# Graph attention loop on one core: a ring of four buffers for the carried sums, stores one group later, and the copy of probabilities, the weighting and the sums one group further apart

## The chip, the cores and the metric

The kernel runs on one core of one Trainium2 chip. The metric is the device time of one execution in microseconds. The engines are named as the profile names them: PE is TensorE's matmuls and PEld its weight loads, DVE is VectorE, ACT is ScalarE, POOL is GpSimd, and SP is the engine that here only issues DMAs. L1626 is line 1626 of the kernel before.

## The reference

A graph of 12,500 nodes with 128 features and 200,000 edges, sorted by destination, goes through two layers. Layer 0 is an equivariant convolution over the edges. Layer 1, which the change touches, is attention over incoming edges and a feed-forward block:

```python
q = (x @ Wq).reshape(n, H, D); k = (x @ Wk).reshape(n, H, D); v = (x @ Wv).reshape(n, H, D)
scores = jnp.einsum('ehd,ehd->eh', q[row], k[col]) / math.sqrt(D)   # row: source, col: destination
smax = segment_max(scores, col); exp = jnp.exp(scores - smax[col]); ssum = segment_sum(exp, col)
alpha = exp / (ssum[col] + 1e-08)
out = segment_sum(v[row] * alpha[..., None], col)                   # loops (i, i) are added to the edges
x1 = _layernorm(x + out.reshape(n, C) @ Wo + bo, g1, b1)
return _layernorm(x1 + gelu(x1 @ Wf1 + bf1) @ Wf2 + bf2, g2, b2)    # and one more _layernorm(x + ...) after it
```

## The kernel before

The sorted edges are cut into 1664 tiles of 128 edges. `prepare`, `edge_convolution` and `finish_convolution` do layer 0; `edge_attention` does layer 1 and the last norms, and it alone is changed.

`edge_attention` works in 416 groups of four tiles (QT = 4). Four groups make a half (104 of them), which shares one transposition of the scores and one pass of maxima. Sixteen groups make an iteration (U = 16, 26 of them). The first nine iterations are written out, the next sixteen are one hardware loop (`Fori`), and the last is written out again. Each engine has its own program with the same numbering: step (i, u) of an engine is what it does at group u of iteration i. The engines are tied together only by semaphores. What stands inside a step is in a fixed order, and an engine never goes past an instruction that waits. q is u % 4.

What the steps do for group j = 16 i + u, by engine:

- POOL gathers the rows of queries and values of the sources (`e_qv`, four indirect DMAs, L1446). It waits for `weighted`, which says that the buffer of the group eight before has been used.
- PE: `distance_t(j+1)` (L1910) and, after `spread_keys(j)` (L1932, one-hot matrix times the keys of the destinations), `distance(j+1)` (L1919). ACT turns both distances into one-hot matrices (L1471, L1480) through one shared PSUM bank.
- DVE: `scores(j)` (L1648 product, L1653 reduction). At q = 3 PE transposes the scores of the half (L2080), DVE does `maxima` (L1662 to L1672) and ACT the exponential (L1600).
- PE `back` transposes the probabilities at q = 0 of the next half (L1941, L1942), ACT `copy_back` puts them into `e_rhs` (L1489), DVE `weigh` multiplies the values by them (L1636; two of the half's four in step q = 0 and two in q = 1).
- PE `sums` of group j - 4 (L1953): one-hot matrix times the weighted rows, into two PSUM banks.
- DVE `add` of group j - 5 (L1626): four dependent additions that carry the running sums of a destination from tile to tile, from bank and tile before into `e_out`, a buffer of two groups. ACT `store` of group j - 6 sends it to DRAM (L1496), 288 KB a group. `add` waits (`stored`) until the store of two groups before has landed.

In DVE's step the order is: the first two additions, a weighting (q = 0 and 1), the other two, the second weighting, scores, at q = 3 the maxima, and `more`. In ACT's step: both one-hot matrices, copy (q = 0), store, `more`, at q = 3 the exponential. In PE's step: `distance_t`, keys, `distance`, `back` (q = 0), `sums`, at q = 3 the transposition of the scores, `more`.

`more(i, u)` of every engine holds parts of two other jobs that are folded into the loop, laid over the 16 steps by hand. The chain (`chain_take`, `chain_max`, `chain_sum`, `chain_carry`, names h_) carries destinations whose edges span tiles of different rows, 64 rows an iteration. The chunks (names f_, 25 of four blocks of 128 nodes) join the sums, apply Wo, the norms and the feed-forward block, and each passes through five iterations after its own. SP's `more` loads what they read and writes the result. After the last iteration a `tail` runs `more` alone for seven more iterations.

Of the kernel before, what the change touches and what calls it, by code (L numbers as in the profile page):

```python
# [1117 lines left out]
def edge_attention(nc, g, a, out_rows):  # L1118


    with ExitStack() as ctx:
# [5 lines left out]
        LAST = 9  # L1127
        idx = sb("e_idx", [P, 2, HALF], I32)
# [16 lines left out]
        out = sb("e_out", [P, 2, QT, W1])  # L1145
# [32 lines left out]
        pre = [sb(f"f_pre{i}", [P, CH, C]) for i in range(3)]  # L1178
# [4 lines left out]
        y2 = sb("f_y2", [P, CH, C])  # L1183
# [28 lines left out]
        stored = [sem(f"e_stored{i}") for i in range(2)]  # L1212
# [107 lines left out]
        def _(sp):  # L1320
# [36 lines left out]
            def more(i, u):  # L1357
                if u == 12:
# [11 lines left out]
                if u == 8:  # L1370
                    c, there = chunk(i, 1)
                    if there:
                        until(sp, normed[0], 4 * c - 3, passed)
                        for k, base in enumerate(numbers(c, 2, NP - P)):
                            sp.dma_start(x1_bo[:, k, :], g.x1s[bass.ds(base, P), 0:C]).then_inc(x1_bo_in, 16)
                if u == 10:
                    k, there = chain_part(i, 1)
                    if there:
                        until(sp, max_ok, k, passed)
                        sp.dma_start(follow[:, :], g.keep[bass.ds(k * CS, CS)].unsqueeze(0).broadcast_to([HEADS, CS])  # L1380
                                     ).then_inc(follow_in, 16)
                if u == 0:
                    c, there = chunk(i, 4)
                    if there:
                        until(sp, normed[2], 5 * c - 3, passed)
                        for k, base in enumerate(numbers(c, 2, NP - P)):
                            sp.dma_start(x1_b2[:, k, :], g.x1s[bass.ds(base, P), C:2 * C]).then_inc(x1_b2_in, 16)
                if u == 5:
                    c, there = chunk(i, 5)
                    if there:  # L1390
                        until(sp, res_ok, c + 1, passed)
                        for k, base in enumerate(numbers(c, 2, NP - P)):
                            sp.dma_start(out_rows[bass.ds(base, P), :], res[:, k, :]).then_inc(written, 16)
# [22 lines left out]
        def _(gp):  # L1416
            def more(i, u):
                if u == 11:
# [6 lines left out]
                if u == 12:  # L1425
                    k, there = chain_part(i, 1)
                    if there:
                        for b in range(2):
                            until(gp, stored[b], 16 * (U // 2) * (k + 1), passed)
# [35 lines left out]
        def _(act):  # L1465
# [52 lines left out]
            def more(i, u):  # L1518
                if u == 2:
# [4 lines left out]
                if u == 1:  # L1524
                    c, there = chunk(i, 5)
                    if there:
                        until(act, written, 16 * CH * c)
                        scaled(2, res, pre[2], c, res_ok)
                    c, there = chunk(i, 4)
                    if there:  # L1530
                        root(1, c, 4 * c + 3)
                if u == 3:
# [4 lines left out]
                if u == 5:  # L1537
# [4 lines left out]
                    if there:  # L1542
                        until(act, rstd_ok[2], c)
                        scaled(1, y2, pre[1], c, y2_ok)
                if u == 6:
# [5 lines left out]
                if u == 8:  # L1551
# [4 lines left out]
                if u == 9:  # L1556
# [28 lines left out]
            def step(i, u):  # L1585
# [5 lines left out]
                if not early(i, u, 4) and q == 0:  # L1591
                    copy_back(*ahead(i, u, -4))
# [601 lines left out]
```

## Time and profile before

| | us |
|---|---|
| median of 3 runs (lowest, highest) | 5255.83 (5252.14, 5256.3) |
| the profiled execution: its time | 5256.75 |
| its span, first to last instruction | 5255.0 |
| PE, DVE, ACT, POOL busy | 4099.4, 3945.8, 2180.7, 3471.6 |
| mean granted TensorE clock | 0.818 |
| the same in layer 0, 200 to 2300 us | 0.89 |

Layer 0 ends at about 2566 us of the span; `edge_attention` takes the rest, with its last exponential at 5123 us and the tail behind it. "Idle before" in a row of the profile is the time in which the engine did nothing just ahead of that instruction, with what ended it. "Issue" there means that the engine waited for nothing that the profile shows. The granted clock has two levels, 1.0 (2.4 GHz) and 0.5 (1.2 GHz); a stretch with both shows a mean.

### The profile page before, as it was taken

The numbers are of one execution on the slowest core, as the hardware profiler recorded it, in microseconds if no ns is written. First come the engines' busy times: TensorE is split into PE (matmuls) and PEld (weight loads), VectorE is DVE, ScalarE is ACT, GpSimd is POOL, SyncE is SP. The second block draws the span as 40 slices with busy tenths as digits, with TensorE's granted clock in tenths as the row PEclk, the third lists the DMA queues.
The fourth block names the chain that finished last, engine by engine and source line by source line (L and its number), as shares of the span: only waits on it lengthen the run. The fifth ranks groups of instructions, "written<-read, shape, count | busy, mean of one in ns | idle before, by whom it ended". The sixth has DMA issues, their size and how long they took to land.

```text
span 5255.0 us, 102406 instructions
## 1 busy us (share of the span) xinstructions
PE 4099.4 (78%) x18211; PEld 3011.2 (57%) x18211; DVE 3945.8 (75%) x11060; ACT 2180.7 (41%) x4602; POOL 3471.6 (66%) x3523
## 2 busy tenths in 40 slices
PE   4777777777777777767688888888788878878885
PEld 4555555555555555545466666666565656666663
DVE  4788888888888888876467777766777677677775
ACT  3444444444444444433222234444444444444445
POOL 1777777777777777744577777666666666666650
PEclk8888988989898888889777778778777776777787
DMA  5565555555555555557677777766666666666662
GB/s 169 183 205 183 158 161 154 160 158 161 158 161 157 155 154 157 159 160 223 191 214 216 221 211 220 204 188 195 190 189 190 193 188 191 191 195 191 190 191 58
DMA packets 1112144, 945.16 MB, mean 180 GB/s; under 512 B 178854, under 2 KB 1027803, under 8 KB 1111843
## 3 DMA queue, kind: packets, MB, share of 16 engines
q0 software_dynamic: 135824, 334.41, 23.1%
q10 hardware_dynamic: 439440, 341.69, 19.9%
q1 hardware_dynamic: 536579, 266.20, 17.9%
q14 instruction: 254, 2.08, 0.1%
q8 instruction: 47, 0.77, 0.1%
HBM read 530.22 MB, written 411.57 MB: 179 GB/s over the span
## 4 chain that ended last, share of the span: by engine, by line
PE 23%; DVE 12%; DMA 6%; issue 6%; ACT 2%; DVEq 1%; ACTq 1%; POOL 0%; SPq 0%; POOLq 0%
PE e_ps_o L1953 7%; DMA table_sums<-e_out 6%; PE e_ps_k L1932 6%; DVE e_out L1626 4%; PE f_ps_b L1967 2%; PE e_ps_d L1919 2%; PE e_ps_d L1910 2%; DVE e_prod L1648 2%; DVE e_rhs L1636 1%; PE f_ps_b L1961 1%; DVE e_score L1653 1%; PE f_ps_a L1961 1%; PE e_ps_s L2080 1%; DVE f_raw L1687 1%; ACTq L1496 1%
## 5 line engine op out<-in xcount | busy, mean ns | idle before, releaser
L1446 POOL DMA_INDIRECT e_qv<-table_qv,e_idx x1664 | 1646.7, 990 | 819.1 <-issue 462.0
L656 POOL DMA_INDIRECT c_x<-table_f,c_idx x1664 | 1658.4, 997 | 585.3 <-issue 507.7
L815 PE MATMUL c_ps_s<-c_msg,c_hot 128*128 128x256 f32 x3328 | 1000.4, 453 | 489.9 <-DVEq L765 448.4
L815 PEld LDWEIGHTS c_ps_s<-c_msg,c_hot 128*128 128x128 f32 x3328 | 695.7, 219 | 753.6 <-DVE c_out L775 606.3
L1953 PE MATMUL e_ps_o<-e_rhs,e_hot 128*128 128x144 f32 x3328 | 764.9, 382 | 329.7 <-DVE e_rhs L1636 185.8
L1626 DVE SCALAR_TENSOR_TENSOR e_out<-e_out,same_block,e_ps_o 128x144 f32<-128x144 f32 x1664 | 603.5, 363 | 396.7 <-DMA table_sums<-e_out 167.9
L1953 PEld LDWEIGHTS e_ps_o<-e_rhs,e_hot 128*128 128x128 f32 x3328 | 612.3, 253 | 451.7 <-DVE e_out L1626 228.3
L775 DVE SCALAR_TENSOR_TENSOR c_out<-c_out,same_block,c_ps_s 128x256 f32<-128x256 f32 x1664 | 787.9, 473 | 18.9 <-DMA table_sums<-c_out 18.2
L668 ACT ACTIVATE c_hid<-c_ps_h 128x256 f32<-128x256 f32 x416 | 159.8, 384 | 1187.4 <-PE c_ps_h L795 1156.7
L1932 PE MATMUL e_ps_k<-e_keys,e_hot_t 128*128 128x128 f32 x3328 | 622.9, 345 | 0.0
L1932 PEld LDWEIGHTS e_ps_k<-e_keys,e_hot_t 128*128 128x128 f32 x3328 | 529.7, 242 | 131.5 <-issue 131.5
L1471 ACT ACTIVATE e_hot_t<-e_ps_d,one 128x512 f32<-128x512 f32 x416 | 284.3, 683 | 739.6 <-PE e_ps_d L1910 672.1
L675 ACT ACTIVATE c_apart<-column,rel 128x128 f32<-128x128 f32 x1664 | 526.1, 390 | 0.0
L804 PE MATMUL c_ps_w<-w_mix,c_hid 128*128 128x256 f32 x1664 | 490.9, 423 | 0.9 <-ACT c_hid L668 0.9
L738 DVE TENSOR_TENSOR c_vy<-c_x,y 128x384 f32<-128x384 f32 x416 | 232.8, 560 | 327.1 <-DMA c_x<-table_f,c_idx 256.6
L1480 ACT ACTIVATE e_hot<-e_ps_d,one 128x512 f32<-128x512 f32 x416 | 286.0, 687 | 438.9 <-PE e_ps_d L1919 394.2
L1636 DVE TENSOR_TENSOR e_rhs<-e_qv,e_rhs 128x512 f32<-128x512 f32 x416 | 285.2, 686 | 183.4 <-ACT e_rhs L1489 183.3
L804 PEld LDWEIGHTS c_ps_w<-w_mix,c_hid 128*128 128x128 f32 x1664 | 371.9, 224 | 72.3 <-ACT c_hid L668 2.4
L681 ACT ACTIVATE c_hot<-c_apart,one 128x512 f32<-128x512 f32 x416 | 300.3, 722 | 37.2
L795 PE MATMUL c_ps_h<-c_attr,w_hidden 16*128 16x256 f32 x832 | 296.1, 435 | 24.1 <-DMA c_attr<-in_attr 24.1
L1648 DVE TENSOR_TENSOR e_prod<-e_ps_k,e_qv 128x512 f32<-128x512 f32 x416 | 284.6, 684 | 28.9 <-DMA e_qv<-table_qv,e_idx 16.6
L1653 DVE TENSOR_REDUCE e_score<-e_prod 128x32 f32<-128x512 f32 x416 | 285.5, 686 | 15.9
(288 smaller groups left out, 4939.9 us busy)
## 6 DMA issues: line engine op xcount, KB each, us to landing
table_sums<-c_out ACTq DMA_DIRECT2D x416, 512.0 KB
table_sums<-e_out ACTq DMA_DIRECT2D x416, 288.0 KB
e_keys<-table_k SPq DMA_DIRECT2D x1664, 64.0 KB
c_attr<-in_attr SPq DMA_DIRECT2D x1664, 4.0 KB
c_x<-table_f,c_idx POOLq DMA_INDIRECT x1664
e_qv<-table_qv,e_idx POOLq DMA_INDIRECT x1664
table_resets<-reset SPq DMA_DIRECT2D x8, 1664.0 KB
e_reset<-table_resets SPq DMA_DIRECT2D x104, 128.0 KB
```

What stands on the lines that cost most here:

```text
L656: gp.indirect_dma_start(x_src[:, u % 4, k, :], None, g.f0, bass.IndirectOffsetOnAxis(ap=idx[:, h, c:c + 1], axis=0)).then_inc(gathered[u % ...
L675: last = nc.scalar.activation(apart[:, b, k, :], g.column[:, :], ACT.Abs, bias=g.rel[:, bass.ds(j * QT + k, 1)], scale=-1.0)
L775: v.scalar_tensor_tensor(out[:, b, k, :], before, g.same_block[:, bass.ds(j * QT + k, 1)], ps_s[b][k // 2][:, W0 * (k % 2):W0 * (k % 2) + ...
L804: last = nc.tensor.matmul(ps_w[u % 2][:, 2 * pair:2 * pair + 2, :], hid[:, u % 2, P * pair:P * pair + P], g.w_mix[:, :, :], start=True, st ...
L815: last = nc.tensor.matmul(ps_s[u % 2][k // 2][:, W0 * (k % 2):W0 * (k % 2) + W0], hot[:, u % 2, k, :], msg[:, u % 2, k, :], start=True, st ...
L1446: gp.indirect_dma_start(qv[:, h, c, :], None, g.qv, bass.IndirectOffsetOnAxis(ap=idx[:, h, c:c + 1], axis=0)).then_inc(gathered[h][q], 16)
L1626: v.scalar_tensor_tensor(out[:, b, k, :], before, g.same_block[:, bass.ds(j * QT + k, 1)], ps_o[m][:, W1 * (k % 2):W1 * (k % 2) + W1], ALU ...
L1636: v.tensor_tensor(rhs[:, h, ts, 0:C].rearrange("p t (x d) -> p t x d", d=HD), qv[:, h, ts, C:2 * C].rearrange("p t (x d) -> p t x d", d=HD ...
L1648: v.tensor_tensor(prod[:, :, :], ps_k[u % 2][:, :, :], qv[:, h, QT * q:QT * q + QT, 0:C], ALU.mult).then_inc(multiplied, 1)
L1653: v.tensor_reduce(score[:, QT * HEADS * q:QT * HEADS * (q + 1)], prod[:, :, :].rearrange("p t (x d) -> p t x d", d=HD), AX.X, ALU.add).the ...
L1932: last = nc.tensor.matmul(ps_k[u % 2][:, k, :], hot_t[:, u % 2, k, :], keys[:, h, QT * q + k, :], start=True, stop=True)
L1953: last = nc.tensor.matmul(ps_o[m][:, W1 * (k % 2):W1 * (k % 2) + W1], hot[:, h, QT * q + k, :], rhs[:, h, QT * q + k, :], start=True, stop ...
```

## The change

- `e_out` holds four groups instead of two (RING = 4), with a `stored` semaphore for each. `add` of group j waits for the store of group j - 4 instead of j - 2. The room comes from work buffers of the chunks: `f_pre` and `f_y2` go, and the sums before the norms are written over `f_x1_bo` and `f_x1_b2`, so that SP loads these later, behind other semaphores (`z_ok`, `res_ok`).
- `back` and `copy_back` move from q = 0 to q = 1, the weightings from q = 0 and 1 to q = 1 and 2. `sums` goes from four groups behind to six, `add` from five to seven, `store` from six to nine.
- Every part of `more` moves by about two steps, with a few exceptions: on PE the transposition of the chain's rows comes behind half of `ffn_out` at u = 14, and `chain_take` follows at the start of u = 15; on ACT the four GELUs stand at u = 10 and 12 and the exponential of a half between them; on SP the loads of `f_x1_bo`, `h_follow` and of the next chunk stand together at u = 15.

```diff
-        out = sb("e_out", [P, 2, QT, W1])
+        out = sb("e_out", [P, RING, QT, W1])
...
-        pre = [sb(f"f_pre{i}", [P, CH, C]) for i in range(3)]
+        pre1 = sb("f_pre1", [P, CH, C])
...
-        stored = [sem(f"e_stored{i}") for i in range(2)]
+        stored = [sem(f"e_stored{i}") for i in range(RING)]
...
+                if u == 15:
+                    c, there = chunk(i, 1)
+                    if there:
+                        until(sp, z_ok, c, passed)
+                        for k, base in enumerate(numbers(c, 2, NP - P)):
+                            sp.dma_start(x1_bo[:, k, :], g.x1s[bass.ds(base, P), 0:C]).then_inc(x1_bo_in, 16)
+                    k, there = chain_part(i, 1)
+                    if there:
+                        until(sp, max_ok, k, passed)
+                        sp.dma_start(follow[:, :], g.keep[bass.ds(k * CS, CS)].unsqueeze(0).broadcast_to([HEADS, CS])
+                                     ).then_inc(follow_in, 16)
+                if u == 15:
                     c, there = chunk(i, 0)
...
             def store(i, u):
                 j = i * U + u
                 act.wait_ge(added, QT * (j + 1))
-                act.dma_start(table[:, bass.ds(j * QT, QT), :], out[:, u % 2, :, :]).then_inc(stored[u % 2], 16)
+                act.dma_start(table[:, bass.ds(j * QT, QT), :], out[:, u % RING, :, :]
+                              ).then_inc(stored[u % RING], 16)
...
-                if not early(i, u, 4) and q == 0:
-                    copy_back(*ahead(i, u, -4))
-                if not early(i, u, 6):
-                    store(*ahead(i, u, -6))
+                if not early(i, u, 5) and q == 1:
+                    copy_back(*ahead(i, u, -5))
+                if not early(i, u, 9):
+                    store(*ahead(i, u, -9))
...
-                j, b = i * U + u, u % 2
+                j, b = i * U + u, u % RING
                 v.wait_ge(summed, 2 * j + m + 1)
-                if m == 0 and not early(i, u, 2):
-                    v.wait_ge(stored[b], 16 * (U // 2 * i + (u - 2) // 2 + 1))
+                if m == 0 and not early(i, u, RING):
+                    v.wait_ge(stored[b], 16 * (U // RING * i + u // RING))
...
+            def step(i, u):
+                q = u % 4
                 if u == 15:
                     k, there = chain_part(i, 1)
                     if there:
...
                         chain_take(k)
-                if not early(i, u, 5):
-                    add(*ahead(i, u, -5), 0)
-                if q < 2 and not early(i, u, 4):
-
-                    weigh(*ahead(i, u, q - 4))
-                if not early(i, u, 5):
-                    add(*ahead(i, u, -5), 1)
-                if q < 2 and not early(i, u, 4):
-                    weigh(*ahead(i, u, q - 3))
+                if not early(i, u, 7):
+                    add(*ahead(i, u, -7), 0)
+                if q in (1, 2) and not early(i, u, 5):
+
+                    weigh(*ahead(i, u, q - 6))
+                if not early(i, u, 7):
+                    add(*ahead(i, u, -7), 1)
+                if q in (1, 2) and not early(i, u, 5):
+                    weigh(*ahead(i, u, q - 5))
                 scores(i, u)
...
-                if u == 12:
+                if u == 14:
                     c, there = chunk(i, 3)
                     if there:
                         ffn_out(c, CH // 2, CH)
-                if u == 13:
                     k, there = chain_part(i, 1)
                     if there:
                         pe.wait_ge(copied, min(4 * i + 3, 4 * NI) if isinstance(i, int) else 4 * i + 3)
...
-                if not early(i, u, 4):
-                    if q == 0:
-                        back(*ahead(i, u, -4))
-                    sums(*ahead(i, u, -4))
+                if q == 1 and not early(i, u, 5):
+                    back(*ahead(i, u, -5))
+                if not early(i, u, 6):
+                    sums(*ahead(i, u, -6))
```

## Rows read from the trace of the kernel before

**Rows 1.** Windows over the loop, then over a slow and a fast stretch of it.
```profile
core 0: us, PE busy (x) PEld busy (x) DVE busy (x) ACT busy (x) POOL busy (x), PEclk, DMA share, GB/s
...
2700.00:5100.00 2400.00, 1987.19 (x10201) 1499.25 (x10201) 1734.70 (x4585) 985.00 (x1611) 1598.19 (x1616) 0.76 0.70 199
...
4018.00:4038.00 20.00, 18.21 (x73) 13.75 (x73) 15.68 (x48) 6.66 (x12) 12.16 (x13) 0.51 0.56 160
...
4061.00:4104.00 43.00, 36.01 (x227) 27.66 (x227) 30.84 (x84) 18.60 (x29) 29.93 (x31) 0.94 0.72 207
```

**Rows 2.** Waits from 2600 us on: engine, line, releaser, us in total, times, longest.
```profile
POOL e_qv L1446 <- DVE e_rhs L1636: 349.7, 133, 7.9
...
PE e_ps_o L1953 <- DVE e_rhs L1636: 185.8, 103, 4.7
DVE e_rhs L1636 <- ACT e_rhs L1489: 183.3, 86, 4.5
DVE e_out L1626 <- DMA table_sums<-e_out: 167.9, 122, 3.7
...
PE e_ps_o L1953 <- DVE e_out L1626: 136.0, 206, 3.8
...
DVE e_out L1626 <- issue: 89.6, 41, 3.8
...
DVE h_acc L1702 <- PE e_ps_s L2049: 13.0, 9, 6.1
```

**Rows 3.** Timeline where a half ends and the next begins: start, us, engine, instruction.
```profile
4077.11 3.33 PE L1967 MATMUL f_ps_b<-f_wf,f_hid 128*128 128x128 f32 x16
...
4077.84 0.28 DVE L1672 TENSOR_TENSOR e_diff<-e_ps_s,e_top 128x128 f32<-128x128 f32 x1
...
4080.37 0.39 PE L1910 MATMUL e_ps_d<-e_rel,e_row 5*128 5x512 bf16 x1
...
4082.27 0.27 PE L1942 MATMUL e_ps_s<-ident,e_top_end 128*128 128x128 f32 x1
...
4083.28 0.69 DVE L1636 TENSOR_TENSOR e_rhs<-e_qv,e_rhs 128x512 f32<-128x512 f32 x1 [4.39 <-ACT e_rhs L1489]
...
4084.11 1.45 PE L1953 MATMUL e_ps_o<-e_rhs,e_hot 128*128 128x144 f32 x8 [1.57 <-DVE e_rhs L1636]
...
4085.40 1.95 PE L1967 MATMUL f_ps_b<-f_wf,f_hid 128*128 128x128 f32 x16
```

**Rows 4.** Timeline of a store and the additions that wait for it.
```profile
4089.42 0.38 ACTq L1496 DMA_DIRECT2D table_sums<-e_out  x1
...
4092.03 0.39 PE L1910 MATMUL e_ps_d<-e_rel,e_row 5*128 5x512 bf16 x1
...
4093.22 1.86 DVE L1626 SCALAR_TENSOR_TENSOR e_out<-e_out,same_block,e_ps_o 128x144 f32<-128x144 f32 x4 [2.10 <-DMA table_sums<-e_out]
...
4097.16 0.39 PE L1910 MATMUL e_ps_d<-e_rel,e_row 5*128 5x512 bf16 x1
```

**Rows 5.** DVE where an iteration of the hardware loop begins.
```profile
4108.99 0.86 DVE L1626 SCALAR_TENSOR_TENSOR e_out<-e_out,same_block,e_ps_o 128x144 f32<-128x144 f32 x2 [3.70 <-issue]
```

**Rows 6.** PE at the lower clock: sums that waited, then the step behind them.
```profile
4032.57 2.28 PE L1953 MATMUL e_ps_o<-e_rhs,e_hot 128*128 128x144 f32 x8 [1.32 <-DVE e_rhs L1636]
4034.79 0.60 PE L1910 MATMUL e_ps_d<-e_rel,e_row 5*128 5x512 bf16 x1
4035.32 2.08 PE L1932 MATMUL e_ps_k<-e_keys,e_hot_t 128*128 128x128 f32 x8
4037.33 0.60 PE L1919 MATMUL e_ps_d<-e_row,e_rel 5*128 5x128 bf16 x4
```

**Rows 7.** SP's queue: last transfer of a chunk's loads, then the next half's.
```profile
4100.52 0.33 SPq L1369 DMA_DIRECT2D f_self<-table_x1s  x1
4105.06 0.33 SPq L1334 DMA_DIRECT2D e_idx<-table_src  x1
```

**Rows 8.** Groups of instructions by line from 2700 to 5100 us.
```profile
L1446 POOL DMA_INDIRECT e_qv<-table_qv,e_idx x1567 | 1553.5, 991 | 787.0 <-issue 433.4 <-DVE e_rhs L1636 349.4 <-DMA table_sums<-e_out 2.1
...
L1653 DVE TENSOR_REDUCE e_score<-e_prod 128x32 f32<-128x512 f32 x390 | 267.6, 686 | 15.0
```

More of the change, by code:

```diff
@@ L1369, in more @@
                             sp.dma_start(self_s[:, k, :], g.x1s[node, 2 * C:2 * C + HEADS]).then_inc(own_in, 16)
[L1370 to L1393, printed above, removed]
             def step(i, u):
@@ L1518, in more @@
             def more(i, u):
-                if u == 2:
+                if u == 1:
+                    c, there = chunk(i, 2)
+                    if there:
+                        act.wait_ge(acc_turned, c + 1)
+                        until(act, o_ok, c)
+                        nc.scalar.activation(acc_t[:, :, :], ps_a[:, :, :], ACT.Copy).then_inc(acc_t_ok, 1)
+                if u == 3:
+                    c, there = chunk(i, 5)
+                    if there:
+                        until(act, written, 16 * CH * c)
+                        scaled(2, res, x1_b2, c, res_ok)
+                    c, there = chunk(i, 4)
+                    if there:
+                        root(1, c, 4 * c + 3)
+                if u == 4:
                     k, there = chain_part(i, 2)
@@ L1523, in more @@
                         nc.scalar.activation(h_coef[:, :, :], h_coef[:, :, :], ACT.Exp).then_inc(coef_ok, 1)
[L1524 to L1532, printed above, removed]
+                if u == 5:
                     c, there = chunk(i, 1)
@@ L1577, in more @@
                         root(2, c, 5 * c + 4)
-                if u == 15:
-                    c, there = chunk(i, 1)
-                    if there:
-                        act.wait_ge(acc_turned, c + 1)
-                        until(act, o_ok, c)
-                        nc.scalar.activation(acc_t[:, :, :], ps_a[:, :, :], ACT.Copy).then_inc(acc_t_ok, 1)
             def step(i, u):
@@ L1607, in _ @@
             copy_back(NI - 1, U - 4)
-            for u in range(U - 6, U):
+            for u in range(U - 9, U):
                 store(NI - 1, u)
             tail(more)
-            for b in range(2):
-                act.wait_ge(stored[b], 16 * NG // 2)
+            for b in range(RING):
+                act.wait_ge(stored[b], 16 * NG // RING)
         @block.vector
@@ L1890, in _ @@
                 weigh(NI - 1, u)
-            for u in range(U - 5, U):
+            for u in range(U - 7, U):
                 for m in range(2):
@@ L1987, in more @@
                     if there:
+                        gather_parts(c, CH // 2, CH).then_inc(acc_turned, 1)
+                if u == 2:
+                    c, there = chunk(i, 2)
+                    if there:
                         pe.wait_ge(acc_t_ok, c + 1)
@@ L2092, in _ @@
             back(NI - 1, U - 4)
-            for u in range(U - 4, U):
+            for u in range(U - 6, U):
                 sums(NI - 1, u)
```

129 lines of the change are left out of this document (67 added, 62 removed).

## The prediction

> **What bounds the kernel now.** The windows come first [rows 1]. From 2700 to 5100 us, the loop that the change touches, PE is busy 1987 of 2400 us, DVE 1735, POOL 1598 and ACT 985. No engine is full, so the loop is bound by engines that wait for one another. PE's share hangs on its clock, 0.76 here. Within one iteration a stretch at 0.51 has PE busy 18.2 of 20 us, and one at 0.94 has it busy 36.0 of 43. In the first PE sets the pace; in the second there is room on PE, and DVE sets it.
>
> The table of waits comes second, for both engines of that pair [rows 2]. DVE loses 183.3 us in front of the weighting, which waits for ACT's copy of the probabilities, and 167.9 us (122 times) in front of the additions, which wait for a store to land. PE loses 185.8 us in front of the sums, for the weighting, and 136.0 us for the additions. POOL's 349.7 us are idle time of an engine with room: 991 ns and 0.3 us of issue each make 5.2 us a group [rows 8] where a group takes 2400/390 = 6.2 us.
>
> The additions also show 89.6 us of "issue", 41 times, up to 3.8. That looks like stores too, but the timeline says otherwise [rows 5]: a gap of 3.7 us stands once where an iteration of the hardware loop begins. It belongs to the jump back, which stays. I count none of it.
>
> The third view is the timeline where a half ends [rows 3]. The maxima end at 4078.12. PE is at half of `ffn_out` until 4080.44, then needs distances and keys until `back` is out at 4082.54; the copy follows, and at 4083.28 DVE, idle for 4.39 us, starts weighting. PE's sums wait for that. So one chain runs through DVE, ACT, PE, ACT, DVE and PE at every half.
>
> **The change, part by part.** The sum is made against the profiled execution's own 5256.75 us, 0.9 above the median.
>
> *Ring of four.* A store issued at 4089.42 holds additions back until 4093.22 [rows 4]: it lands within 3.8 us, and the additions asked for it 1.7 us after its issue (3.8 less the 2.10 of waiting). Now they ask one step later; the shortest steps are about 5.1 us (4092.03 to 4097.16 on PE) [rows 4]. 1.7 + 5.1 = 6.8 us is above 3.8, so the wait should go whole. What is it worth? Nothing where PE sets the pace, all of it where DVE does. Bounds: 0 and -168. I take half, -84, as the clock of 0.76 means about half of the time at either level.
>
> *Copy and weighting at q = 1.* From the end of the maxima M, DVE does four additions (1.86 [rows 4]), scores (two of 0.686 = 1.37 [rows 8]), and two more additions (0.9), with `more` between. DVE is busy 1735/390 = 4.45 us a group [rows 1]; less additions, weighting (0.69) and scores, 0.53 a group or 2.1 a half is left, most of it in these two steps, and I take 2.4. So it asks for the copy at M + 6.5. The copy needs PE: distance of the first step (M + 2.0, an estimate: ACT's exponential and one-hot matrix come before it), sums (1.45 [rows 3]), then `distance_t` to the end of `back`, 4080.37 to 4082.54 = 2.2, gaps of 0.6, and ACT 0.7 + 0.4: M + 7.4 to 7.9 at the high clock. At the low clock sums take 2.28 and the step's front 4034.79 to 4037.93 = 3.1, `back` 0.7 [rows 6]: about M + 9.7. So the wait is 0.9 to 1.4 us at the high clock and 3.2 at the low one, against 183.3/104 = 1.76 a half now. In the low stretches DVE has slack. I take 1.5: 104 x (1.5 - 1.76) = -27. Bounds: 0.5 (-131) and 3.3 (+160) a half.
>
> *Sums two steps behind.* PE no longer waits for the weighting. Where PE sets the pace that is a gain of its own: 1.32 us in the low stretch [rows 6], which I count for one half in four, 26 x -1.3 = -34. In the other halves it comes with the DVE terms. Bounds: 0 and -186.
>
> *`chain_take` behind `ffn_out`.* This is a new wait. Today DVE waits 13.0 us for the chain's rows in the whole stage [rows 2]. In the new order PE does the last sums of step 14, half of `ffn_out` (16 matmuls, 1.95 or 3.33 us [rows 3]), and three small transpositions (0.5) before DVE may begin step 15. After its last additions DVE has only a weighting and scores (2.1 us) to do, so it waits 0.9 + 1.95 + 0.5 - 2.1 = 1.3 us at least, and up to 3 when PE comes late out of step 13, where the other half of `ffn_out` stands. 26 x 2.1 = +55. Bounds: +34 and +78. Behind DVE stand its additions and scores, and so PE's sums.
>
> *Drain and queues.* The last group leaves two additions' steps and three store steps later: DVE has two more groups to add (2 x 1.86) [rows 4], +4; bounds 0 and +12. SP now issues four loads and `h_follow` more ahead of the load of the next half, about 2.8 us; between the last chunk load and the next half's first there are 4105.06 - 4100.85 = 4.2 us [rows 7]. If that cover is gone, indices come late, but their gathers now start a step later too: 0. POOL starts its gathers one step (about 6 us) later. A half's sixteen take 4 x 5.2 = 21 us of about 25, and their scores come a half later: 0, and +20 if they queue. ACT loads one table more an iteration, at u = 12, and is busy 985 of 2400 us: 0. The jump's 3.7 us stays.
>
> Sum: -84 - 27 - 34 + 55 + 4 = -86, so 5256.75 - 86 = 5170.75; against the median, 5170.
>
> *The clock.* Waits taken off PE make it denser. In the rows the densest stretch has the low level and the looser one the high level [rows 1], so I expect no gift, and the sum holds the clock at 0.76. The Trainium skill (TensorE: Matmul & The Clock Gate, "Part 1: The HAM clock gate") says the opposite: the slow state is the default and activity releases it, so a denser PE would keep 2.4 GHz for more of the time. This trace does not bear it out between those two stretches. By that rule the time is that of rival 2.
>
> **The rivals.**
>
> 1. *DVE sets the pace throughout.* Then the store wait counts whole (-168) and the sums' -34 stays, the copy goes to 0.9 us a half (-89), the chain wait costs 55 and the drain 4: 5256.75 - 232, about 5025. For it: both DVE waits are largest at the high clock. Against it: PE at 18.2 of 20 us in the low stretch.
> 2. *The clock rises.* At the low clock a step of PE without `more` takes about 5.4 us (0.60, 2.08, 0.60, 2.28), at the high one about 3.4. If a mean of 0.84 came out instead of 0.76, 16% of 2560 us, or 410 us, would be done at the high level: 410 x (1 - 3.4/5.4) = 152, half of it on the path: -76 more, about 5095. Against it: [rows 1].
> 3. *The ring's gain is PE's already* (the change does not do what it says). DVE's waits for stores go, and the same time shows up in front of the copy and of `chain_take`; only the sums' term and the drain are left, and some of the chain wait eats it: 5245 to 5265, say 5255. For it: the two engines' waits are of equal size, 350 against 320 us, so each may only hide the other's.
> 4. *Slower.* The copy now stands behind PE's whole step q = 0, with its sums and its `more`, instead of ahead of the sums. If that makes DVE wait the low clock's 3.2 us at every half, 104 x (3.2 - 1.76) = +150, with stores -84, sums -34, chain +55 and drain +4: +91, about 5350. It decides from 1.76 + (84 + 34 - 59)/104 = 2.3 us a half. For it: the walk for the low clock. Against it: in those stretches DVE has time to spare.
>
> **How the numbers follow.** Forecast 5170 with 0.55, its own range 5110 to 5225; rival 1 0.15, rival 2 0.06, rival 3 0.13, rival 4 0.11. The lower end, 5040, leaves out a part of rival 1; the upper, 5285, leaves out most of rival 4: together no more than 0.2. A change within 0.2% (10 us) is not told from none by a measurement of this kernel. Faster: forecast, rivals 1 and 2, and a third of rival 3, 0.80. Within 0.2%: half of rival 3 and a sliver of the forecast's edge, 0.08. Slower: 0.12.
>
> **What would show each step.** Right: no wait of L1626 for a DMA; the wait of PE's sums for the weighting near 0, part of it turned into waits for the additions; DVE's wait for the copy at 130 to 170 us; a new wait of DVE's `h_acc` copy for PE, 35 to 80 us; the gap of 3.7 us at the jump unchanged; clock of the loop 0.74 to 0.78. Wrong: a copy wait above 240 us (rival 4), a clock at or above 0.82 (rival 2), a sum of DVE's waits as large as now (rival 3), or gathers that DVE waits for.

## The result and the profile after

| | before | after |
|---|---|---|
| median (lowest, highest), us | 5256.05 (5252.14, 5256.3), 4 runs | 5218.84 (5215.75, 5223.48), 4 runs |
| span of the profiled execution | 5255.0 | 5217.1 |
| mean granted clock | 0.818 | 0.822 |

The ratio is 0.9932, 95% interval 0.9914 to 0.9949. The change gains 37 us, less than half of the 86 forecast. Lines of the changed kernel stand one or two lower: L1625 is the addition, L1635 the weighting, L1487 the copy, L1952 PE's sums.

The windows over the loop, as in [rows 1], show PE and DVE as full as before and the clock 0.01 higher:

```profile
2700.00:5100.00 2400.00, 1968.58 (x10327) 1520.63 (x10327) 1755.09 (x4672) 1022.82 (x1653) 1568.91 (x1608) 0.77 0.70 200
```

The waits from 2600 us on, which answer to [rows 2] (engine, line, releaser, us in total, times, longest):

```profile
PE e_ps_o L1952 <- DVE e_out L1625: 260.2, 198, 3.8
DVE e_rhs L1635 <- ACT e_rhs L1487: 219.0, 99, 4.8
...
PE e_ps_d L1918 <- ACT e_hot_t L1469: 136.8, 94, 3.1
...
DVE e_fwd L1661 <- PE e_ps_s L2079: 91.4, 103, 2.3
...
DVE h_acc L1701 <- PE e_ps_s L2051: 50.1, 22, 5.6
DVE e_out L1625 <- issue: 48.3, 16, 3.7
...
DVE e_prod L1647 <- PE e_ps_k L1931: 40.9, 43, 2.2
...
DVE e_prod L1647 <- DMA e_qv<-table_qv,e_idx: 25.7, 22, 2.4
```

The waits of the kernel before that these answer to and that were not among its rows:

```profile
PE e_ps_d L1919 <- ACT e_hot_t L1471: 67.9, 63, 2.3
...
DVE e_fwd L1662 <- PE e_ps_s L2080: 57.4, 104, 0.8
...
DVE e_prod L1648 <- PE e_ps_k L1932: 11.6, 14, 1.5
...
DVE e_prod L1648 <- DMA e_qv<-table_qv,e_idx: 3.9, 2, 3.3
```

Read them as a sum. The wait for stores (167.9) is gone. The copy wait rose from 183.3 to 219.0, `h_acc` from 13.0 to 50.1, and the three others, in front of the maxima and of the scores, from 57.4 + 11.6 + 3.9 = 72.9 to 91.4 + 40.9 + 25.7 = 158.0. These waits of DVE were 437.1 us together and are 427.1. On PE the wait for the weighting (185.8) is gone, but that for the additions rose from 136.0 to 260.2 and that for the one-hot matrix from 67.9 to 136.8. So most waits changed their names.

One row of the kernel before needs a second look, the 89.6 us of "issue" in front of the additions, 41 times [rows 2]. Of them 15 gaps of 3.5 to 3.8 us, 54.6 together, stand where the hardware loop turns, one of 1.0 where it is entered, and 25, 34.0 together and none above 2.7, stand in the iterations that are written out. There every such gap ends 2.5 to 4.7 us after the issue of the store that the additions wait for, as the named wait in [rows 4] does (3.8):

```profile
2747.23 0.38 ACTq L1496 DMA_DIRECT2D table_sums<-e_out  x1
...
2750.64 1.63 DVE L1626 SCALAR_TENSOR_TENSOR e_out<-e_out,same_block,e_ps_o 128x144 f32<-128x144 f32 x4 [2.17 <-issue]
```

In the changed kernel one gap of 0.24 us is left outside the loop's turns. So these were waits for stores too, though the profile names none, and DVE lost about 202 us to stores, not 168.

The timeline of the changed kernel from the end of a half to the weighting of the next shows what happens there (start, us, engine, instruction, idle before). It is the half at which the loop turns, one of four in an iteration:

```profile
3954.03 0.28 DVE L1671 TENSOR_TENSOR e_diff<-e_ps_s,e_top 128x128 f32<-128x128 f32 x1
...
3957.37 1.85 DVE L1625 SCALAR_TENSOR_TENSOR e_out<-e_out,same_block,e_ps_o 128x144 f32<-128x144 f32 x4 [3.06 <-issue]
...
3958.28 0.76 PE L1952 MATMUL e_ps_o<-e_rhs,e_hot 128*128 128x144 f32 x4 [2.21 <-DVE e_out L1625]
...
3960.02 2.77 PE L1979 MATMUL f_ps_a<-ident,f_acc 128*128 128x128 f32 x12
...
3962.72 0.56 PE L1909 MATMUL e_ps_d<-e_rel,e_row 5*128 5x512 bf16 x1
...
3964.79 0.27 PE L1941 MATMUL e_ps_s<-ident,e_top_end 128*128 128x128 f32 x1
...
3964.90 0.66 PE L1952 MATMUL e_ps_o<-e_rhs,e_hot 128*128 128x144 f32 x4
3965.40 0.38 ACT L1487 ACTIVATE e_rhs<-e_ps_s 128x256 f32<-128x256 f32 x1
...
3965.81 0.69 DVE L1635 TENSOR_TENSOR e_rhs<-e_qv,e_rhs 128x512 f32<-128x512 f32 x1 [1.69 <-ACT e_rhs L1487]
...
3966.42 0.85 DVE L1625 SCALAR_TENSOR_TENSOR e_out<-e_out,same_block,e_ps_o 128x144 f32<-128x144 f32 x2
3967.20 0.68 DVE L1635 TENSOR_TENSOR e_rhs<-e_qv,e_rhs 128x512 f32<-128x512 f32 x1
...
3967.33 0.76 PE L1952 MATMUL e_ps_o<-e_rhs,e_hot 128*128 128x144 f32 x4 [1.78 <-DVE e_out L1625]
...
3968.02 0.38 PE L1909 MATMUL e_ps_d<-e_rel,e_row 5*128 5x512 bf16 x1
```

The maxima end at 3954.31. DVE stands for the loop's jump (3.06), PE's sums wait 2.21 us for the additions behind it, PE's part of the chunk (L1979) lasts until 3962.79, and only then come the distances, keys and `back`. DVE has waited 1.69 us at the weighting by 3965.81. Its second additions stand behind that weighting, so PE waits 1.78 us in the middle of its sums although their inputs were weighted long ago. PE's next step, which feeds DVE's scores, starts that much later. I call this the circle: a late copy holds DVE, DVE's additions hold PE, and a late PE makes what it owes DVE late. The timeline shows the first two links; the third is an argument.

The other three halves have no jump, and they wait longer:

```profile
3991.60 0.69 DVE L1635 TENSOR_TENSOR e_rhs<-e_qv,e_rhs 128x512 f32<-128x512 f32 x1 [2.62 <-ACT e_rhs L1487]
...
4016.17 0.69 DVE L1635 TENSOR_TENSOR e_rhs<-e_qv,e_rhs 128x512 f32<-128x512 f32 x1 [2.31 <-ACT e_rhs L1487]
...
4038.51 0.39 PE L1918 MATMUL e_ps_d<-e_row,e_rel 5*128 5x128 bf16 x4 [1.47 <-ACT e_hot_t L1469]
...
4040.01 0.69 DVE L1635 TENSOR_TENSOR e_rhs<-e_qv,e_rhs 128x512 f32<-128x512 f32 x1 [2.03 <-ACT e_rhs L1487]
```

The table has the means over the 15 iterations that follow a turn of the loop. M is the end of a half's maxima, and times are us after it. The last column is read from the iteration shown.

| half | DVE asks | copy done | wait | in front of the copy |
|---|---|---|---|---|
| first, with the jump | 10.0 | 11.6 | 1.7 | the jump, PE's wait for additions (2.2), the chunk's transpositions (2.8) |
| second | 7.1 | 9.7 | 2.6 | PE waits 2.8 for a one-hot matrix behind ACT's table loads; clock 0.58 |
| third | 6.3 | 8.5 | 2.2 | one table load ahead of the exponential; clock 0.65 |
| fourth | 5.9 | 7.9 | 2.0 | PE waits 1.5 for a one-hot matrix behind two GELUs and their table load |

In all four PE then waits 1.1 to 1.8 us in the middle of its sums for the second additions.

### The profile page after: what moved, and what is told of

The parts are those of the page before. It is cut to its first block, busy times and chain, and to the rows that moved or that the text cites. A ratio compares the mean times of both kernels' runs of the same rounds, so it can differ in the third digit from the quotient of the medians.

```text
span 5217.1 us, 102544 instructions
## 1 busy us (share of the span) xinstructions
PE 4044.5 (78%) x18211; PEld 3005.5 (58%) x18211; DVE 3939.0 (76%) x11060; ACT 2205.7 (42%) x4623; POOL 3434.6 (66%) x3523
## 4 chain that ended last, share of the span: by engine, by line
PE 24%; issue 8%; DVE 7%; ACT 6%; POOL 3%; ACTq 1%; DMA 1%; DVEq 1%; SPq 0%; POOLq 0%
PE e_ps_o L1952 7%; PE e_ps_k L1931 6%; DVE e_out L1625 3%; POOL e_qv L1444 3%; PE e_ps_d L1918 2%; PE f_ps_b L1966 2%; PE e_ps_d L1909 2%; PE f_ps_b L1960 1%; PE f_ps_a L1979 1%; ACTq L1494 1%; ACT f_hid L1514 1%; ACT e_hot_t L1469 1%; PE f_ps_a L1960 1%; DVE e_prod L1647 1%; DVE e_rhs L1635 1%
## 5 line engine op out<-in xcount | busy, mean ns | idle before, releaser
L1444 POOL DMA_INDIRECT e_qv<-table_qv,e_idx x1664 | 1625.1, 977 | 812.7 <-issue 474.5
L815 PE MATMUL c_ps_s<-c_msg,c_hot 128*128 128x256 f32 x3328 | 986.3, 448 | 496.9 <-DVEq L765 439.2
L1952 PE MATMUL e_ps_o<-e_rhs,e_hot 128*128 128x144 f32 x3328 | 758.7, 380 | 263.1 <-DVE e_out L1625 260.2
L1952 PEld LDWEIGHTS e_ps_o<-e_rhs,e_hot 128*128 128x128 f32 x3328 | 611.5, 253 | 354.2 <-DVE e_out L1625 285.0
L1625 DVE SCALAR_TENSOR_TENSOR e_out<-e_out,same_block,e_ps_o 128x144 f32<-128x144 f32 x1664 | 601.5, 361 | 195.7 <-issue 48.3
L1635 DVE TENSOR_TENSOR e_rhs<-e_qv,e_rhs 128x512 f32<-128x512 f32 x416 | 284.9, 686 | 222.8 <-ACT e_rhs L1487 222.7
L1647 DVE TENSOR_TENSOR e_prod<-e_ps_k,e_qv 128x512 f32<-128x512 f32 x416 | 284.9, 685 | 95.8 <-DMA e_qv<-table_qv,e_idx 45.3
L1918 PE MATMUL e_ps_d<-e_row,e_rel 5*128 5x128 bf16 x1664 | 195.1, 248 | 138.4 <-ACT e_hot_t L1469 138.1
```

Of the source, the lines that this page charges most:

```text
L815: last = nc.tensor.matmul(ps_s[u % 2][k // 2][:, W0 * (k % 2):W0 * (k % 2) + W0], hot[:, u % 2, k, :], msg[:, u % 2, k, :], start=True, st ...
L1444: gp.indirect_dma_start(qv[:, h, c, :], None, g.qv, bass.IndirectOffsetOnAxis(ap=idx[:, h, c:c + 1], axis=0)).then_inc(gathered[h][q], 16)
L1625: v.scalar_tensor_tensor(out[:, b, k, :], before, g.same_block[:, bass.ds(j * QT + k, 1)], ps_o[m][:, W1 * (k % 2):W1 * (k % 2) + W1], ALU ...
L1635: v.tensor_tensor(rhs[:, h, ts, 0:C].rearrange("p t (x d) -> p t x d", d=HD), qv[:, h, ts, C:2 * C].rearrange("p t (x d) -> p t x d", d=HD ...
L1647: v.tensor_tensor(prod[:, :, :], ps_k[u % 2][:, :, :], qv[:, h, QT * q:QT * q + QT, 0:C], ALU.mult).then_inc(multiplied, 1)
L1952: last = nc.tensor.matmul(ps_o[m][:, W1 * (k % 2):W1 * (k % 2) + W1], hot[:, h, QT * q + k, :], rhs[:, h, QT * q + k, :], start=True, stop ...
```

## The experiments

Each was timed in five rounds, against runs of the kernel before on the same chip. A point of the ratio (0.01) is 53 us.

**1. The ring alone**, on the kernel before.

```diff
+        RING = 4
-        out = sb("e_out", [P, 2, QT, W1])
+        out = sb("e_out", [P, RING, QT, W1])
...
-                j, b = i * U + u, u % 2
+                j, b = i * U + u, u % RING
-                if m == 0 and not early(i, u, 2):
-                    v.wait_ge(stored[b], 16 * (U // 2 * i + (u - 2) // 2 + 1))
+                if m == 0 and not early(i, u, RING):
+                    v.wait_ge(stored[b], 16 * (U // RING * i + u // RING))
```

> The kernel before with the ring of four alone: additions wait for the store of four groups before; no lag and no part of more is moved, and the store still follows the additions by one step. Theory A (the store waits counted, and the later copy, the table loads and the chain's rows took the gain back): the 168 us of DVE's store waits go, and the time falls by 60 to 110 us, more than the whole change's 37. Theory B (the ring's gain belongs to PE, which sets the pace): DVE's store waits go, its waits for the copy and PE's waits grow in their place, and the time falls by less than 30 us.

Measured: 5070.04 us, ratio 0.9624 (0.9611 to 0.9638), a gain beyond what either theory allowed. Its waits, and the windows over the loop of the kernel before and of this one, to 4900 us, as this kernel ends at 5068:

```profile
PE e_ps_o L1954 <- DVE e_rhs L1637: 190.5, 102, 4.6
...
DVE e_rhs L1637 <- ACT e_rhs L1490: 134.9, 68, 4.2
...
PE e_ps_o L1954 <- DVE e_out L1627: 53.4, 108, 3.8
```

```profile
2700.00:4900.00 2200.00, 1822.77 (x9329) 1375.20 (x9328) 1586.99 (x4188) 896.65 (x1467) 1467.17 (x1483) 0.75 0.70 198
...
2700.00:4900.00 2200.00, 1828.56 (x10057) 1390.19 (x10057) 1705.46 (x4523) 971.78 (x1590) 1562.82 (x1590) 0.80 0.75 213
```

The ring is worth 198 us, about the 202 that DVE lost to stores. The waits did not simply go one for one: the copy wait falls by 48 us and PE's wait for additions by 83, while DVE's waits for keys and gathers in front of the scores rise from 15.5 to 82.1, and the clock is 0.80 instead of 0.75. What each of these adds to the time is not shown. The rest of the change, with the ring in place, costs 160 us.

**2. The distances alone**: the changed kernel with a ring of two, and with the store one group nearer so that two buffers suffice.

```diff
-        RING = 4
+        RING = 2
-                if not early(i, u, 9):
-                    store(*ahead(i, u, -9))
+                if not early(i, u, 8):
+                    store(*ahead(i, u, -8))
```

> The changed kernel with a ring of two again and the store one step behind the additions; copy, weighting, sums and more stay where the change put them. Theory A: the store waits of some 150 us come back and the time rises to 5290 to 5330 us, above the kernel before. Theory B: DVE waits for stores where it would have waited for the copy or for PE anyway, and the time is 5220 to 5250 us.

Measured: 5240.48 us, ratio 0.9939 (0.9925 to 0.9952). Its waits:

```profile
PE e_ps_o L1952 <- DVE e_out L1625: 259.2, 230, 3.8
DVE e_out L1625 <- DMA table_sums<-e_out: 171.9, 129, 4.6
...
DVE e_rhs L1635 <- ACT e_rhs L1487: 92.3, 85, 4.1
```

This is the changed kernel within the intervals (0.9932), as the second theory had it. The 171.9 us of store wait, and the unnamed gaps (86.7 us of "issue", 41 times), are back. With the change's distances the ring takes them away and the copy wait grows by 219.0 - 92.3 = 126.7: the ring's gain is not told from zero here, while it was 198 us at the old distances.

**3. The copy first**: on PE `back`, on ACT `copy_back` ahead of the one-hot work in step q = 1 of the changed kernel.

```diff
                 h, q, n, m = half_of(i, u)
+                if not early(i, u, 5) and q == 1:
+                    copy_back(*ahead(i, u, -5))
                 if not late(i, u, 1):
                     one_hot_t(*ahead(i, u, 1))
...
-                if not early(i, u, 5) and q == 1:
-                    copy_back(*ahead(i, u, -5))
...
                 h, q, n, m = half_of(i, u)
+                if q == 1 and not early(i, u, 5):
+                    back(*ahead(i, u, -5))
                 if not late(i, u, 1):
                     distance_t(*ahead(i, u, 1))
...
-                if q == 1 and not early(i, u, 5):
-                    back(*ahead(i, u, -5))
```

> The changed kernel, but in step q = 1 PE transposes the probabilities (back) ahead of the distances and keys, and ACT copies them ahead of its one-hot matrices. Theory A (the copy behind PE's whole front of the step is what DVE waits for, and PE's second half of the sums waits for DVE in turn): DVE's wait for the copy falls from 219 us to below 60, PE's wait for the additions from 260 us to below 150, and the time falls by 60 to 150 us against the changed kernel. Theory B (PE sets the pace anyway): the wait for the copy falls, waits for keys and for the transposed scores rise by as much, and the time stays within 20 us of the changed kernel's 5219.

Measured: 5051.9 us, ratio 0.958 (0.9564 to 0.9595), 3.5 points below the changed kernel and more than the 150 us that the theory allowed, though PE's wait for the additions stayed above the 150 that it asked for. Its waits:

```profile
PE e_ps_o L1952 <- DVE e_out L1625: 174.7, 159, 3.8
...
DVE e_rhs L1635 <- ACT e_rhs L1487: 24.2, 34, 2.8
```

**4. The additions first**: in the changed kernel DVE does both pairs of additions ahead of both weightings. It leaves the copy where it is in the program and takes the additions out from behind the waiting weighting.

```diff
                 if not early(i, u, 7):
                     add(*ahead(i, u, -7), 0)
+                if not early(i, u, 7):
+                    add(*ahead(i, u, -7), 1)
                 if q in (1, 2) and not early(i, u, 5):
                     weigh(*ahead(i, u, q - 6))
-                if not early(i, u, 7):
-                    add(*ahead(i, u, -7), 1)
```

> The changed kernel with one exchange in DVE's step: both pairs of additions come before both weightings, so that no addition stands behind a weighting that waits for the copy. Theory (circular wait: PE's second half of the sums waits for additions that stand behind the waiting weighting, and so the late copy holds PE as well): PE's wait in front of the sums for the additions falls from 260 us to under 180, the wait for the copy stays at 180 to 230, and the time falls to a ratio of 0.975 to 0.985. Rival (the late copy costs by DVE's own idle time alone; PE's wait is only the other side of it): ratio 0.990 to 0.996, as the changed kernel.

Measured: 5092.69 us, ratio 0.9691 (0.9676 to 0.9706), more than the theory had asked for. Its waits, and the step that answers to the timeline above:

```profile
PE e_ps_o L1951 <- DVE e_out L1625: 211.0, 191, 3.8
...
DVE e_rhs L1635 <- ACT e_rhs L1487: 97.9, 78, 4.0
```

```profile
3922.37 0.27 PE L1940 MATMUL e_ps_s<-ident,e_top_end 128*128 128x128 f32 x1
...
3922.48 1.45 PE L1951 MATMUL e_ps_o<-e_rhs,e_hot 128*128 128x144 f32 x8
3922.98 0.38 ACT L1487 ACTIVATE e_rhs<-e_ps_s 128x256 f32<-128x256 f32 x1
...
3923.39 1.29 DVE L1635 TENSOR_TENSOR e_rhs<-e_qv,e_rhs 128x512 f32<-128x512 f32 x2 [0.27 <-ACT e_rhs L1487]
...
3923.86 0.38 PE L1908 MATMUL e_ps_d<-e_rel,e_row 5*128 5x512 bf16 x1
```

PE's sums run through in 1.45 us, so the second link is cut. The copy wait, expected to stay at 180 to 230 us, halved, but not because the copy comes sooner. Over some 100 halves of each trace DVE asks at M + 7.5 instead of 6.4, as it does 0.85 us of additions first, and the copy is done at M + 8.3 instead of 8.5. So this edit does two things at once: DVE works where it stood idle, and PE is no longer held. The first is worth 104 x 0.85 = 88 us at most, an estimate, and the time fell by 2.4 points, 127 us; the second, or the clock (0.79 against 0.77), made the rest. No run parts the two.

**5 and 6. The same exchange where there is no circle**: on the ring alone, and on the version of experiment 9, whose copy comes early.

> The kernel before with the ring of four, and on DVE both pairs of additions ahead of both weightings. Theory (the order matters where PE has sums of older groups to do while DVE waits for the copy, which is so only with the change's distances; here PE's sums wait for the very weighting): no gain over the ring alone, ratio 0.960 to 0.968. Rival (the order is good in any version and says nothing of the change): 0.935 to 0.950.

> The changed kernel with copy first, chain rows first and the roots' table loads away from the exponential (ratio 0.955), and both pairs of additions ahead of both weightings. Theory (the circle of PE and DVE is broken already once the copy comes early, so the order adds nothing): 0.951 to 0.958. Rival (the order has its own worth, the 2.6% that it brought in the changed kernel): 0.930 to 0.945.

Measured: 5100.2 us, 0.9689 (0.9672 to 0.9706), and 5033.62 us, 0.956 (0.9544 to 0.9575). The order gains nothing in either; on the ring alone it costs 0.65 points. So it is not a better order in itself: it paid only where a late copy held additions that were ready. With the copy early (19.6 us of copy wait are left in experiment 9) DVE has no idle time there to fill either, so these two runs do not part the two effects of experiment 4.

**7. The change's distances on the ring alone**, the folded jobs in their old steps, and then with the copy first as in 3. On ACT:

```diff
-                if not early(i, u, 4) and q == 0:
-                    copy_back(*ahead(i, u, -4))
-                if not early(i, u, 6):
-                    store(*ahead(i, u, -6))
+                if not early(i, u, 5) and q == 1:
+                    copy_back(*ahead(i, u, -5))
+                if not early(i, u, 9):
+                    store(*ahead(i, u, -9))
```

> The kernel before with the ring of four and the change's lags (copy and weighting at q = 1 and 2, sums six, additions seven and stores nine groups behind), but with every part of more where it was before. Theory A (the later copy, behind PE's distances and keys of a step that starts right behind another, takes the ring's gain): 60 to 130 us above the ring alone (0.9624 of before), at a ratio of 0.974 to 0.987. Theory B (the parts of more in their new places take it: roots and tables, the chain's rows): within 20 us of the ring alone, ratio 0.958 to 0.966.

> The kernel before with the ring of four and the change's lags, its folded jobs at their old steps, and the copy of probabilities (PE's back, ACT's copy) first in step q = 1. Without the last edit this kernel had a ratio of 0.9955, the ring alone 0.9624. Theory (the loss of the lags is the place of the copy, and a rest of about 1% that comes from the sums being one more group behind): 0.955 to 0.970, wait for the copy under 60 us. Rival (the lags cost by something else as well, and the copy's place matters only together with the moved jobs of the chunks): above 0.975.

Measured: 5235.41 us, 0.9955 (0.9939 to 0.9971), with a copy wait of 270.4 us and a wait of PE for the additions of 370.8; and 5041.8 us, 0.9593 (0.9576 to 0.9611), with 71.9 and 203.0. The first lost more than its theory allowed. The distances cost 3.3 points with the copy behind PE's distances and keys; with the copy ahead of them the kernel is 0.3 points below the ring alone. No run has the copy first at the old distances, so it is open whether the distances then cost nothing or cost what the early copy gives. Where the folded jobs went matters little beside that: with either place of the copy the intervals of these two kernels overlap those of the changed kernel and of experiment 3.

**8. Two single terms.** The chain's rows ahead of `ffn_out` at u = 14, and the three square roots of the norms at u = 2, 6 and 14 instead of 3, 7 and 15, so that no table load for them stands between a half's maxima and its exponential:

```diff
                 if u == 14:
-                    c, there = chunk(i, 3)
-                    if there:
-                        ffn_out(c, CH // 2, CH)
                     k, there = chain_part(i, 1)
...
+                    c, there = chunk(i, 3)
+                    if there:
+                        ffn_out(c, CH // 2, CH)
```

```diff
-                if u == 15:
+                if u == 14:
                     c, there = chunk(i, 4)
                     if there:
                         root(2, c, 5 * c + 4)
```

> The changed kernel with the chain's rows transposed ahead of the second half of ffn_out at u = 14 of PE. DVE's wait in front of chain_take falls from 50 us to about 15. The forecast's own term says a gain of 30 to 55 us; if DVE only waits for the keys or the scores instead, the time stays within 10 us of the changed kernel (ratio 0.993).

> The changed kernel with the three square roots of the norms on ACT one step earlier (u = 2, 6 and 14 in place of 3, 7 and 15), so that no table is loaded for them between the maxima of a half and its exponential. Theory A (two table loads stand in the chain from the maxima to the next one-hot matrix): PE's wait for that matrix falls from 137 us to 60 to 80, and the time falls by 20 to 70 us. Theory B (that wait is slack): the wait falls and the time stays within 10 us of 5219.

Measured for the rows: 5218.03 us, 0.9925 (0.9907 to 0.9943), the `h_acc` wait down from 50.1 to 14.6 and the time that of the changed kernel: 10.5 of these 35.5 us came back in the copy wait (229.5), and most of the rest in smaller waits in front of the scores and additions. For the roots: 5176.87 us, 0.9826 (0.9813 to 0.984), 1.1 points, with PE's wait for the one-hot matrix down from 136.8 to 95.8. The timeline of the changed kernel shows what they did:

```profile
3981.61 0.28 DVE L1671 TENSOR_TENSOR e_diff<-e_ps_s,e_top 128x128 f32<-128x128 f32 x1
...
3982.04 0.30 ACT L1507 ACTIVATE f_std<-f_stat,f_eps 128x4 f32<-128x4 f32 x1
3982.35 1.28 ACT L1599 ACT_TABLE_LOAD   x1
...
3983.65 0.31 ACT L1599 ACTIVATE e_prob<-e_diff 128x128 f32<-128x128 f32 x1
3983.86 0.67 ACT L1469 ACTIVATE e_hot_t<-e_ps_d,one 128x512 f32<-128x512 f32 x1
...
3984.59 0.60 PE L1918 MATMUL e_ps_d<-e_row,e_rel 5*128 5x128 bf16 x4 [2.83 <-ACT e_hot_t L1469]
```

The maxima are ready at 3981.89, the exponential starts 1.76 us later, behind the root and a load that brings its own table back, and PE loses 2.83 us.

**9. All three edits together**: copy first, rows first, roots early.

> The changed kernel with all three edits: probabilities transposed and copied first in step q = 1, the chain's rows ahead of ffn_out, and the roots one step earlier. If the three costs are separate, they add: 183 + 58 + 30 us off the changed kernel, a ratio near 0.943, below both kernels and below the ring alone. If they are one stall seen at three places, the ratio is that of copy_first, 0.955 to 0.960.

Measured: 5020.17 us, 0.955 (0.9534 to 0.9567), the fastest median of all, though its interval does not part it from 5033.62 (experiment 6) or 5025.56 (experiment 10). So the three costs do not add: they are mostly one stall. The roots' 1.1 points shrank to at most 0.3 once the copy came early. DVE's longest wait is now one that was 3.9 us before the change, for gathers:

```profile
DVE e_prod L1648 <- DMA e_qv<-table_qv,e_idx: 88.1, 58, 4.7
```

**10. The sums one group later or nearer.** Sums five, additions six and store seven groups behind on the ring alone; and the same distance of five and six (store eight) on experiment 9 and on the second kernel of 7, which have six and seven.

```diff
-                if not early(i, u, 6):
-                    sums(*ahead(i, u, -6))
+                if not early(i, u, 5):
+                    sums(*ahead(i, u, -5))
```

> The kernel before with the ring of four, and sums, additions and stores one group later, while back, copy, weighting and more stay. PE's wait of 190 us for the weighting in front of the sums goes. Theory A (that wait lies on the way where PE sets the pace): 30 to 90 us below the ring alone, ratio 0.945 to 0.957. Theory B (it only turns into waits for the additions, which stand behind the weighting that waits for the copy): within 15 us of the ring alone, ratio 0.960 to 0.965.

> The best version so far (the changed kernel with copy first, chain rows first and the roots' table loads away from the exponential, ratio 0.955) with the sums five groups behind instead of six, the additions six instead of seven and the store eight instead of nine. Theory (a group more of distance between weighting and sums costs about 1%, as it did on the ring alone: +1.05%): 0.942 to 0.950. Rival (with the copy early the sums wait for the weighting as they did before, so the distance pays for itself): 0.955 to 0.965, with a wait of PE for the weighting above 100 us.

> The same two edits (copy first, sums five groups behind, additions six, store eight) on the kernel before with the ring of four, weightings at q = 1 and 2, its folded jobs at their old steps. Theory: about 1% below the run with the sums six behind; with the copy early it should end below the ring alone, 0.945 to 0.960. Rival: not below the ring alone (0.962 or more), as the place of the folded jobs or the wait of the sums for the weighting takes it back.

Measured: 5117.35 us, 0.9729 (0.9715 to 0.9744), 1.05 points above the ring alone; 5025.56, 0.9569 (0.9556 to 0.9583); and 5061.96, 0.9632 (0.9616 to 0.9648). In the first PE's wait for the weighting is gone (190.5 before) and its wait for the additions is 269.4 instead of 53.4. Nearer gains nothing where the copy is early: my expectation for both missed, and for the first run too, which neither theory had so slow.

## Why the prediction was wrong

The direction was right and the time lies in its range; the gain was less than half, and terms of both signs failed.

- **"It belongs to the jump back, which stays. I count none of it."** Wrong for 34 of the 89.6 us: 25 of the 41 gaps were waits for stores in the written-out iterations. The one gap that I showed was a jump, and I took it for all. So the bound of 168 was too low by 34.
- **"Ring of four ... I take half, -84."** The wait went whole, as forecast, but its worth is no fixed share. At the old distances it is 198 us, above my upper bound of 168; at the change's distances it is not told from zero (experiments 1 and 2). I priced the edits one by one and added them, and these two do not add.
- **"Copy and weighting at q = 1 ... -27."** This step failed most. I took 1.5 us a half, and 219.0/104 = 2.1 was measured: the wait rose by 36 us instead of falling by 27. The two ends of the walk were nearly right where no jump stands. DVE asks at M + 5.9 to 7.1 (6.5 in the sum), and the copy is done at M + 7.9 and 8.5 (7.4 to 7.9) and, in the half at clock 0.58, at M + 9.7, as in the walk for the low clock. What failed is what I made of them. I leaned to the high clock's 0.9 to 1.4 us, as DVE "has slack" at the low one; DVE waited 2.2 and 2.6 us in the two halves with a slow stretch. And I gave PE gaps of 0.6 us, where it waits 2.8 and 1.5 us for a one-hot matrix behind ACT's table loads, which I had put at 0. In the half with the jump both ends were 3.5 us and more later, with PE's `more`, which I had named in rival 4 and left out of the sum, and the wait between them was the smallest, 1.7 us. Besides, a wait of DVE here is also one of PE's, through the second additions. Putting the copy first gives 3.5 points (experiment 3), and taking the additions out from behind the weighting gives 2.4 (experiment 4); the two overlap and are not to be added.
- **"Sums two steps behind ... -34."** Wrong sign where it was tried alone: one group more costs 55 us on the ring (experiment 10). The wait moved from the weighting to the additions. I expected "part of it" to: in the changed kernel it was 124 of 186 us, with 69 more in front of the one-hot matrix, and on the ring alone more than all of it (190.5 went, 216.0 came). That the circle is the reason here too fits its waits (older sums behind a weighting that waits), but this kernel was not run with the additions first, so it is argued only.
- **"`chain_take` behind `ffn_out` ... +55."** The wait came, 37 us more against 55, and taking it away is worth nothing (experiment 8), as other waits grow.
- **"ACT loads one table more ...: 0."** Failed: I compared ACT's busy time with 2400 us and did not ask where the loads stand. Moving three square roots, with the number of loads the same (196 from 2600 us on), gained 56 us (experiment 8).
- **Drain, queues, jump, POOL.** The jump's gap stayed: 15 gaps of 2.9 to 3.7 us, 48.1 together, one for each turn of the hardware loop, against 54.6 before. DVE's wait for gathers grew only from 3.9 to 25.7 us. The drain was not measured by itself.
- **The clock** held, 0.77 against 0.76, as the sum assumed.

Of the rivals, the third is the mechanism that was seen: DVE's waits are nearly as large as before (427.1 against 437.1, or 471.1 with the unnamed store waits), and the stores' share is found in front of the copy and of `chain_take` (73 us), and, which I had not said, of the maxima and scores (85). Its 5255 was 36 us too high and the forecast 49 us too low. It had 0.13; the sign I gave for it, equal waits of the two engines, was written down and not weighed. Rival 4's 150 us of copy wait did not come.

## What to carry to other kernels

When two engines wait for each other by equal amounts, do not price the edits singly: follow one whole period through both engines in their program order, with everything that stands in between, and ask of each wait which instructions behind it someone else needs. Look at every half or step of the period, not at the one with the longest gap. Work that is ready and that another engine needs goes ahead of an instruction that may wait, but only where the other engine does not need that instruction more: the same exchange of additions and weighting gained 2.4 points in one version and cost 0.65 in another. A result that an idle engine needs goes ahead of the work for later groups. A wait that the profile gives to nothing ("issue") is to be looked up gap by gap. A busy share says nothing of where an instruction stands; a table load in a gap is free, the same load between maxima and exponential was not.

## What the runs showed of the hardware

The granted clock often moved with the waits. From 2700 to 4900 us the kernel before has 9329 matmuls and a clock of 0.75, the ring alone 10057 and 0.80: less waiting on PE and a higher level go together between these two kernels. It does not hold for every pair: the first kernel of experiment 7 has more waiting on PE than the kernel before (508 against 463 us in all) and 0.78. And within one iteration the fuller stretch was the slower one [rows 1]. The Trainium skill (TensorE: Matmul & The Clock Gate, "Part 1: The HAM clock gate") says that activity releases the slow state; by that rule the clock adds to a gain once PE's waits fall, and the first two runs agree, while the first kernel of experiment 7 does not. How much of the 198 us came by the clock was not separated.

An ACT table load took 1.28 us, and the exponential started 0.02 us after its end (3982.35 + 1.28 = 3983.63, 3983.65). The Trainium skill (ScalarE: Activation LUTs, "What ACT_TABLE_LOAD costs") gives about 2.66 us with a drain of 1.38 us. The load agrees with the row; no drain stands between load and exponential here, so a switch cost 1.3 us of ACT's time.
